# Two more norms of each MLP moved into the attention block before it, and the second block's first q taken one group earlier

## The chip, the cores and the metric

The kernel runs on one core of a Trainium2 chip. The metric is the device time of one execution in microseconds (us). The core's engines work from queues of their own, in program order, and meet at semaphores: TensorE (PE in the profile, PEld for its weight loads), VectorE (DVE), ScalarE (ACT), GpSimd (POOL) and SyncE (SP), which here only issues DMAs.

## The reference, cut to what matters

```python
x = x + tanh(g_xattn) * xattn(_layernorm(x), ctx)
x = x + tanh(g_ffn)   * moe(_layernorm(x))          # 8 experts, top 2

def xattn(xx, ee, ...):
    x = _ln(xx, ln1)
    x = x + mha(x, x, a1...)      # causal mask after the softmax
    x = _ln(x, ln2)
    return x + mha(x, ee, a2...)  # keys and values from the context

def mha(x, y, ...):
    xn, yn = _ln(x, lnx), _ln(y, lny)
    q, k, v = xn @ wq, yn @ wk, yn @ wv              # 16 heads of 32
    a = softmax(q k^T / sqrt(32))
    x_out = x + (a v) @ li1_w + li1_b
    h = gelu(_ln(x_out, ln3) @ li2_w + li2_b)        # 128 -> 512
    return x_out + h @ li3_w + li3_b
```

x is 64 x 128 x 128 (batches, tokens, channels), the context 64 x 77 x 64, all float32. The norm meant in the title is `_ln(x_out, ln3)`, with which each MLP begins.

## The kernel before, in words

**Stages.** The 64 batches are 16 groups of 4 (`G`, `BG`). Five stages follow one another, each over all groups: attention block 1 (`attention`, name "a1"), its MLP (`mlp`), attention block 2 ("a2"), and `finale`, which holds the second MLP, the gate and the routed experts. The first three are one block of instructions for every engine; `finale` is a second one, which no engine enters before all engines have left the first. Its first DMAs (the experts' weights, then the rows of x) are issued there.

**An attention block** runs in chunks: chunk n is 4 heads of one group, 64 chunks in all (`CHUNKS`). PE computes scores, DVE takes their maxima (L813), ACT the exponentials and their sums (L660), DVE the reciprocals (L830), POOL scales by them (`scale`, L1052), PE transposes (`turn`, L495), DVE takes these out of PSUM (L822, L826), PE multiplies by v (`values`, L517), DVE takes the result (`normalise`, L838), PE projects it (`project_out`, L532) and DVE adds it to the residual (`residual`, L846). Between these stand the "pieces": the transposes and the products for q, k and v of the next group, each with a PSUM bank that has to be taken before it is used again. The order of every engine is written out by hand in these functions. After the last chunk, each engine has some written-out lines in `program`, here called the tail; the last four projections go to one bank and are added by one instruction (L976).

**An MLP** runs group after group. For group g, DVE makes statistics of x_out (`stats3` L172, `aggr3` L179, `variance3` L185), POOL takes the power -1/2 (`power`, L200) and DVE applies it (`norm3`, L192); PE transposes (`turn`, L209), ACT takes that, PE does the first product (`li2`, L1155), ACT the Gelu, PE the second product (`li3`, L1169), and DVE adds the residual (`outcome`, L1262). The MLP's norms run `LEAD` = 4 groups ahead. Groups 0 and 1 have theirs inside the attention block's last chunks (`front_step`); groups 2 and 3 have theirs at the start of the MLP's own program. In round g of the first MLP DVE further normalises what comes out (`stats_y` to `norm_y`), with one power on POOL for both norms, and in its last four rounds the norms ahead are those that attention block 2 needs for its groups 0 and 1.

**The hand-over to block 2.** In the MLP's last rounds PE also does block 2's first pieces and the first scores. `take_first` is DVE's taking of the first q out of PSUM (L799), `first_maxima` the first four maxima. Both stand in DVE's last round. The four v pieces of the first group are taken by DVE (L802) after that round.

```python
if g > 1:
    nc.vector.wait_ge(self.zT_mm, g - 1)            # norm3: buffer z[g % 2] free
...
if same:                                            # piece: bank used before
    eng_, n = taken(g, same[-1])
    pe.wait_ge(taken_sem[eng_], n)
```

## Time and profile before

| | |
|---|---|
| three runs | 1870.81, 1871.35, 1879.85 us, median 1871.35 |
| profiled execution | 1869.89 us, its span 1868.1 us, mean granted TensorE clock 0.942 |
| PE, PEld | 1654.1 us busy (89%), 1237.5 us (66%) |
| DVE, ACT, POOL | 1380.2 us (74%), 1182.5 us (63%), 1116.9 us (60%) |
| attention block 1 | from the start to about 589 us |
| first MLP | to about 727 us |
| attention block 2 | to about 1274 us |
| second MLP, gate, experts | to the end |

A share of the whole span says little here, since the stages have different limits. What matters for this change are three seams: the end of attention block 1, the change from the first MLP to block 2, and the end of block 2. There one reads the rows in order of time: for each instruction its start, its length, and in brackets how long its engine had been idle and which engine ended that. The granted clock is given as a share of 2.4 GHz: 1.00 is the upper of its two levels, 0.50 is 1.2 GHz.

### The profile page before, as it was taken

The page shows a single profiled execution, that of the slowest core. Times are in us where ns is not written, and L with a number is a line of the kernel's source. Part 1 is how long each engine was busy: PE and PEld are TensorE (multiplying, and loading weights), DVE is VectorE, ACT ScalarE, POOL GpSimd, SP SyncE. Part 2 cuts the span into 40 slices and gives each one's busy share as a digit, 9 for nine tenths or more (in the row PEclk, how much of TensorE's full clock was granted, in tenths as well). Part 3 has the DMA queues.
Part 4 walks back from the last instruction along what each step waited for, and adds up shares of the span by engine and source line. Part 5 has one row for each costly group of instructions (what it writes and reads, how often), then busy time and mean ns, then how long its engine had stood idle before and what let it go on. Part 6 is the DMA issues. An engine that isn't in the chain of part 4 may idle for free. (4 is left out here: it accounts for less than half of the span.)

```text
span 1868.1 us, 47845 instructions
## 1 busy us (share of the span) xinstructions
PE 1654.1 (89%) x16440; PEld 1237.5 (66%) x16440; DVE 1380.2 (74%) x4197; ACT 1182.5 (63%) x5362; POOL 1116.9 (60%) x1152
## 2 busy tenths in 40 slices
PE   6899999999977998899999999987989497899960
PEld 3566666666656774567676767665767497889960
DVE  5898999988885776688888888874775475465662
ACT  3888788887874443678787878763544265566640
POOL 3888888888653565556555565532227267760476
PEclk9999999999998997899999999988989699899995
DMA  3000000080000000000000000004001133342342
GB/s 102 13 8 13 8 13 8 8 224 2 2 2 1 1 1 4 3 5 4 6 4 6 4 5 2 2 2 125 28 24 60 40 96 100 107 130 75 99 126 74
DMA packets 116110, 71.75 MB, mean 38 GB/s; under 512 B 18720, under 2 KB 109856, under 8 KB 115872
## 3 DMA queue, kind: packets, MB, share of 16 engines
q1 hardware_dynamic: 98656, 47.59, 9.3%
q0 software_dynamic: 8192, 16.79, 3.1%
q10 hardware_dynamic: 9024, 4.33, 0.9%
q8 instruction: 134, 2.20, 0.5%
q14 instruction: 104, 0.85, 0.2%
HBM read 36.16 MB, written 32.51 MB: 37 GB/s over the span
## 5 line engine op out<-in xcount | busy, mean ns | idle before, releaser
L660 ACT ACTIVATE s_e<-bank,a_nmax 128x128 f32<-128x128 f32 (+1 forms) x2048 | 674.7, 373 | 221.4 <-DVE a_nmax L813 221.2
L1052 POOL TENSOR_TENSOR s_e<-s_e,a_rden 128x512 f32<-128x512 f32 (+1 forms) x512 | 443.1, 869 | 353.1 <-DVE a_rden L830 350.2
L660 ACT ACTIVATION_READ_ACCUMULATOR s_e<-bank,a_nmax 128x1 f32 x2048 | 477.8, 233 | 0.0
L495 PE MATMUL bank<-ident,s_e 128*128 128x128 f32 (+1 forms) x2048 | 330.1, 286 | 50.6 <-POOL s_e L1052 50.2
L495 PEld LDWEIGHTS bank<-ident,s_e 128*128 128x128 f32 (+1 forms) x2048 | 235.5, 146 | 203.1 <-POOL s_e L1052 119.4
L813 DVE TENSOR_REDUCE a_nmax<-bank 128x4 f32<-128x512 f32 (+1 forms) x512 | 283.4, 575 | 9.2 <-PE bank L481 8.8
L1756 ACT ACTIVATE f_he<-bank,f_w 128x128 f32<-128x128 f32 x608 | 173.5, 369 | 98.4 <-PE bank L1664 96.9
L826 DVE COPY s_eT<-bank 77x512 f32<-77x512 f32 x256 | 174.5, 682 | 54.7 <-PE bank L495 50.4
L822 DVE TENSOR_TENSOR s_eT<-bank,later 128x512 f32<-128x512 f32 x256 | 175.7, 686 | 48.0 <-PE bank L495 44.2
L2095 POOL DMA_INDIRECT f_h<-y_slots,f_slot_no x128 | 127.7, 998 | 113.2 <-DMA y_slots<-f_y 74.6
L1664 PE MATMUL bank<-f_xT,f_w 128*128 128x128 f32 x1216 | 166.3, 281 | 12.0 <-issue 10.0
L2083 POOL DMA_INDIRECT x_slots<-xo,f_slot_no x128 | 131.4, 1027 | 68.6 <-issue 68.6
L1676 PE MATMUL bank<-f_w,f_he 128*128 128x128 f32 x1216 | 164.4, 279 | 0.3 <-ACT f_he L1756 0.3
L1664 PEld LDWEIGHTS bank<-f_xT,f_w 128*128 128x128 f32 x1216 | 152.5, 197 | 14.2 <-issue 11.4
L481 PEld LDWEIGHTS bank<-s_k,s_q 32*128 32x128 f32 x4096 | 129.2, 190 | 46.2 <-ACT s_q L640 22.1
L481 PE MATMUL bank<-s_k,s_q 32*128 32x128 f32 (+1 forms) x4096 | 151.1, 285 | 6.2 <-DVE s_q L799 5.4
L1676 PEld LDWEIGHTS bank<-f_w,f_he 128*128 128x128 f32 x1216 | 151.5, 196 | 0.7 <-ACT f_he L1756 0.5
L453 PE MATMUL bank<-zT,a_wq 128*128 128x512 f32 x256 | 140.8, 633 | 1.3 <-ACT zT L631 1.3
L517 PE MATMUL bank<-s_eT,s_v 128*32 128x128 f32 (+1 forms) x4096 | 139.6, 277 | 0.0
L532 PE MATMUL bank<-a_li,s_wide 128*128 128x128 f32 x1024 | 136.8, 278 | 0.2 <-DVE s_wide L838 0.2
L532 PEld LDWEIGHTS bank<-a_li,s_wide 128*128 128x128 f32 x1024 | 126.7, 195 | 0.5 <-DVE s_wide L838 0.5
L517 PEld LDWEIGHTS bank<-s_eT,s_v 128*32 128x32 f32 (+1 forms) x4096 | 105.0, 110 | 16.2 <-issue 1.8
(180 smaller groups left out, 2735.2 us busy)
## 6 DMA issues: line engine op xcount, KB each, us to landing
f_x<-x_slots SPq DMA_DIRECT2D x152, 64.0 KB
y_slots<-f_y SPq DMA_DIRECT2D x152, 64.0 KB
x_slots<-zeros SPq DMA_DIRECT2D x1, 4608.0 KB, 29.2
s_xin<-in_x SPq DMA_DIRECT2D x16, 256.0 KB, 2.9
f_xin<-in_x SPq DMA_DIRECT2D x16, 256.0 KB, 2.8
out<-xr ACTq DMA_DIRECT2D x16, 256.0 KB
x_slots<-zeros SPq DMA_DIRECT2D x1, 3072.0 KB, 13.2
x_slots<-zeros SPq DMA_DIRECT2D x1, 2048.0 KB, 27.4
```

The source lines that it names most:

```text
L481: last = nc.tensor.matmul(ps_s[j][:, bcols(b, keys)], q[g % 2][head_rows(j), c, bcols(b)], k[g % 2][head_rows(j), at:at + keys], start=Tru ...
L495: last = nc.tensor.transpose(ps_t[j % 2][0:keys, bcols(b)], e[:, j, b, :], w.ident[:, :])
L517: last = nc.tensor.matmul(ps_o[head_rows(j), bcols(b)], v[g % 2][:, b, h * HEAD_D:(h + 1) * HEAD_D], eT[:, h % (2 * HPC), bcols(b)], start ...
L532: last = nc.tensor.matmul(bank[:, bcols(b)], oT[g % 2][:, c, bcols(b)], aw.li1[:, c, :], start=(c == 0), stop=(c == HC - 1))
L660: last = nc.scalar.activation(e[:, j, b, :], ps_s[j][:, b * keys:b * keys + keys], ACT.Exp, bias=nmax[:, j, b:b + 1], accum_out=den[:, n % ...
L813: nc.vector.tensor_reduce(nmax[:, j, :], s, axis=AX.X, op=ALU.max, negate=True).then_inc(maxed, 1)
L822: nc.vector.tensor_tensor(dst.rearrange("t (b s) -> t b s", s=SEQ), ps_t[j % 2][:, :].rearrange("t (b s) -> t b s", s=SEQ), over_batches(w ...
L826: nc.vector.tensor_copy(dst, ps_t[j % 2][0:keys, :]).then_inc(turned_out, 1)
L1052: nc.gpsimd.tensor_tensor(e[:, j, :, :], e[:, j, :, :], by, ALU.mult).then_inc(e_scaled, 1)
L1664: last = nc.tensor.matmul(ps_he[p][:, f * P:(f + 1) * P], w1[i % 4][:, f * P:(f + 1) * P], xT[p][:, :], start=True, stop=True)
L1676: last = nc.tensor.matmul(ps_ye[i % 3][:, 0:C], he[i % 2][:, f, :], w2[i % 4][:, f * C:(f + 1) * C], start=(f == 0), stop=(f == FC - 1))
L1756: last = nc.scalar.activation(he[i % 2][:, f, :], ps_he[i % 2][:, f * P:(f + 1) * P], ACT.Relu, bias=w1[i % 4][:, FF + f:FF + f + 1])
```

## The change

Groups 2 and 3 get their norms at the end of the attention block before, in both blocks: the statistics of group 2 at the end of chunk 62 and the rest up to the variance at the end of chunk 63, its norm in the tail; all of group 3 in the tail. POOL's two powers go to both sides of its last `scale`. The loops over groups 2 and 3 at the MLPs' starts are gone. `take_first` moves from DVE's round 15 to round 14, after that round's variances; `first_maxima` stays in round 15 as the text of the program has it.

```diff
-                for g, begin in ((0, CHUNKS - 8), (1, CHUNKS - 5)):
+                for g, begin in ((0, CHUNKS - 8), (1, CHUNKS - 5), (2, CHUNKS - 2)):
                     if n == begin:
                         front.stats3(g)
                     if n == begin + 1:
                         front.aggr3(g)
                         front.variance3(g).then_inc(front.var, 1)
                     if n == begin + 2:
-                        dve.wait_ge(front.rstd_done, g + 1)
-
-                        dve.wait_ge(proj, (G - 2 + g) * NP + Z + 1)
-                        front.norm3(g)
+                        front_norm(g)
+
+            def front_norm(g):
+                dve.wait_ge(front.rstd_done, g + 1)
+                if g < 2:
+
+                    dve.wait_ge(proj, (G - 2 + g) * NP + Z + 1)
+                front.norm3(g)
...
                 normalise(CHUNKS - 2)
+                front_norm(2)
                 residual(CHUNKS - HC - 1)
+                front.stats3(3)
                 normalise(CHUNKS - 1)
+                front.aggr3(3)
+                front.variance3(3).then_inc(front.var, 1)
                 dve.wait_ge(li1_done, CHUNKS)
                 dve.wait_ge(res_done, G)
                 x = w.xo[:, cols(G - 1)]
                 nc.vector.tensor_tensor(x, ps_s[0][:, :], x, ALU.add).then_inc(xo_done, BG)
+                front_norm(3)
                 if not self_attn:
                     dve.wait_ge(xo_done, CHUNKS)
-                    dve.wait_ge(front.z_done, 2)
+                    dve.wait_ge(front.z_done, 4)
...
                     chunk(n)
+                front.power(3, 0, BG)
                 scale(CHUNKS - 1, 3)
+                front.power(4, 0, BG)
...
-            for g in range(2, LEAD):
-                front.stats3(g)
-                front.aggr3(g)
-                front.variance3(g).then_inc(front.var, 1)
-                dve.wait_ge(front.rstd_done, g + 1)
-                front.norm3(g)
             for g in range(G):
                 ahead_stats(g + LEAD)
                 outcome(g)
                 front.aggr3(g + LEAD)
-                if g == G - 1:
-                    behind.take_first()
...
+                if g == G - 2:
+                    behind.take_first()
                 if g == G - 1:
                     behind.first_maxima()
...
-            for n in range(2, LEAD):
-                front.power(n + 1, 0, BG)
```

The last loop left out is POOL's in `mlp`; the same two loops over groups 2 and 3 leave `finale`, on DVE and on POOL.

DVE before, in block 1's tail, from the last reciprocal but one on (`a_rden` are the reciprocals, `s_eT` the transposed exponentials, `s_wide` what `normalise` writes, `xo` the residual, `a1f_st`, `a1f_mv`, `a1f_veps` the MLP norm's statistics):

```order
L830 RECIPROCAL a_rden<-a_den 128x4 [waits a1_exped]
L822 TENSOR_TENSOR s_eT<-bank,later 128x512 [waits a1_turned]
L846 TENSOR_TENSOR xo<-bank,xo 128x128 [waits a1_li1_done]
L822 TENSOR_TENSOR s_eT<-bank,later 128x512 [waits a1_turned]
L838 COPY s_wide<-bank 128x512 [waits a1_valued]
L846 TENSOR_TENSOR xo<-bank,xo 128x128 [waits a1_li1_done]
L838 COPY s_wide<-bank 128x512 [waits a1_valued]
L976 TENSOR_TENSOR xo<-bank,xo 128x512 [waits a1_res_done,a1_li1_done]
L172 BN_STATS a1f_st<-xo 128x6 [waits a1_xo_done]
L172 BN_STATS a1f_st<-xo 128x6 x3
L179 BN_AGGR a1f_mv<-a1f_st 128x2 [waits a1f_stats]
```

DVE in the same place now, from the same reciprocal on:

```order
L179 BN_AGGR a1f_mv<-a1f_st 128x2 [waits a1f_stats]
L179 BN_AGGR a1f_mv<-a1f_st 128x2 x3
L185 TENSOR_SCALAR a1f_veps<-a1f_mv 128x4 [waits a1f_aggr]
L830 RECIPROCAL a_rden<-a_den 128x4 [waits a1_exped]
L822 TENSOR_TENSOR s_eT<-bank,later 128x512 [waits a1_turned]
L846 TENSOR_TENSOR xo<-bank,xo 128x128 [waits a1_li1_done]
L822 TENSOR_TENSOR s_eT<-bank,later 128x512 [waits a1_turned]
L838 COPY s_wide<-bank 128x512 [waits a1_valued]
L192 TENSOR_SCALAR z<-xo,a1f_mv,a1f_rstd 128x128 [waits a1f_zT_mm,a1f_rstd_done]
L192 TENSOR_SCALAR z<-xo,a1f_mv,a1f_rstd 128x128 x3
L846 TENSOR_TENSOR xo<-bank,xo 128x128 [waits a1_li1_done]
L172 BN_STATS a1f_st<-xo 128x6 [waits a1_xo_done]
```

Group 2's aggregates and variance now stand ahead of the last reciprocal, its norm and group 3's statistics ahead of the last `normalise`.

POOL before, at the end of block 1's program and the start of the MLP's (`s_e` are the exponentials that `scale` multiplies, `a1f_rstd` is what `power` writes):

```order
L1029 TENSOR_TENSOR xr<-xr,a_li3b 128x512
L1052 TENSOR_TENSOR s_e<-s_e,a_rden 128x512 [waits a1_recip] x4
L1324 TENSOR_TENSOR xr<-xr,xo 128x512 [waits a1_xo_done,a1_xr_done]
L200 TENSOR_TENSOR a1f_rstd<-a1f_veps,minus_half 128x4 [waits a1f_var] x2
L1324 TENSOR_TENSOR xr<-xr,xo 128x512 [waits a1_xo_done,behind_loaded]
```

POOL in the same place now:

```order
L1061 TENSOR_TENSOR s_e<-s_e,a_rden 128x512 [waits a1_recip] x3
L200 TENSOR_TENSOR a1f_rstd<-a1f_veps,minus_half 128x4 [waits a1f_var]
L1061 TENSOR_TENSOR s_e<-s_e,a_rden 128x512 [waits a1_recip]
L200 TENSOR_TENSOR a1f_rstd<-a1f_veps,minus_half 128x4 [waits a1f_var]
L1329 TENSOR_TENSOR xr<-xr,xo 128x512 [waits a1_xo_done,a1_xr_done]
```

A power now stands between the third and the fourth scale of the last chunk, and waits for DVE's variance. Block 2 has the same two changes.

DVE before, in the MLP's rounds 14 and 15 (`s_q` is what `take_first` writes, `s_xin` holds the outcome, then its norm; the first `z` is of block 2's group 1):

```order
L1303 TENSOR_SCALAR a1f_veps<-a1f_mv 128x4 [waits a1m_aggr_of_y]
L1253 TENSOR_SCALAR z<-xr,a1f_mv,a1f_rstd 128x128 [waits a1f_zT_mm,a1f_rstd_done]
L1253 TENSOR_SCALAR z<-xr,a1f_mv,a1f_rstd 128x128 x3
L1282 TENSOR_SCALAR s_xin<-s_xin,a1f_mv,a1f_rstd 128x128 [waits a1m_mult2]
L1282 TENSOR_SCALAR s_xin<-s_xin,a1f_mv,a1f_rstd 128x128 x3
L1238 BN_STATS a1f_st<-s_yin 77x6 [waits ctx_loaded1]
L1238 BN_STATS a1f_st<-s_yin 77x6 x3
L1262 TENSOR_TENSOR s_xin<-bank,xr 128x512 [waits a1m_yhat_done,a1m_res_done,a1m_down]
L179 BN_AGGR a1f_mv<-a1f_st 128x2 [waits a1f_stats]
L179 BN_AGGR a1f_mv<-a1f_st 128x2 x3
L799 TENSOR_SCALAR s_q<-bank,a_bq 128x512 [waits a2_proj]
```

DVE in the same place now:

```order
L1306 TENSOR_SCALAR a1f_veps<-a1f_mv 128x4 [waits a1m_aggr_of_y]
L799 TENSOR_SCALAR s_q<-bank,a_bq 128x512 [waits a2_proj]
L1264 TENSOR_SCALAR z<-xr,a1f_mv,a1f_rstd 128x128 [waits a1f_zT_mm,a1f_rstd_done]
L1264 TENSOR_SCALAR z<-xr,a1f_mv,a1f_rstd 128x128 x3
L1293 TENSOR_SCALAR s_xin<-s_xin,a1f_mv,a1f_rstd 128x128 [waits a1m_mult2]
L1293 TENSOR_SCALAR s_xin<-s_xin,a1f_mv,a1f_rstd 128x128 x3
```

`s_q` is now written between round 14's variances and the norm that waits for POOL's power.

## Rows read from the trace of the kernel before

**Rows 1.** The page's first line.

```profile
span 1868.1 us, 47845 instructions
```

**Rows 2.** Busy time by stretch; the first line names the columns.

```profile
core 0: us, PE busy (x) PEld busy (x) DVE busy (x) ACT busy (x) POOL busy (x), PEclk, DMA share, GB/s
...
593.80:598.20 4.40, 4.35 (x9) 2.26 (x10) 3.21 (x13) 1.28 (x2) 2.24 (x2) 0.50 0.02 6
...
604.00:719.60 115.60, 113.51 (x674) 84.42 (x674) 89.08 (x401) 47.35 (x72) 74.11 (x55) 1.00 0.01 2
...
728.60:745.20 16.60, 16.60 (x24) 4.98 (x20) 6.98 (x20) 8.11 (x37) 4.88 (x4) 0.50 0.02 5
```

**Rows 3.** In order of time, block 1's tail: start, us, instruction, [idle before].

```profile
574.44 0.17 DVE L830 RECIPROCAL a_rden<-a_den 128x4 f32<-128x4 f32 x1
...
574.69 1.04 POOL L1052 TENSOR_TENSOR s_e<-s_e,a_rden 128x512 f32<-128x512 f32 x1 [0.40 <-DVE a_rden L830]
...
592.68 1.12 DVE L192 TENSOR_SCALAR z<-xo,a1f_mv,a1f_rstd 128x128 f32<-128x128 f32 x4 [1.13 <-POOL a1f_rstd L200]
...
593.85 1.11 PE L209 MATMUL bank<-ident,z 128*128 128x128 f32 x4 [4.48 <-DVE z L192]
...
599.89 3.73 PE L1169 MATMUL bank<-a_li,s_wide 128*128 128x128 f32 x32
```

**Rows 4.** In order of time, norm steps of groups 0, 1 and 2.

```profile
522.95 0.37 DVE L179 BATCH_NORM_AGGREGATE a1f_mv<-a1f_st 128x2 f32<-128x6 f32 x4
...
523.36 0.17 DVE L185 TENSOR_SCALAR a1f_veps<-a1f_mv 128x4 f32<-128x4 f32 x1
...
540.50 0.86 DVE L172 BATCH_NORM_STATS2 a1f_st<-xo 128x6 f32<-128x128 f32 x4
...
541.28 0.16 DVE L830 RECIPROCAL a_rden<-a_den 128x4 f32<-128x4 f32 x1
...
591.63 1.02 POOL L200 TENSOR_TENSOR a1f_rstd<-a1f_veps,minus_half 128x4 f32<-128x4 f32 x1 [14.68 <-DVE a1f_veps L185]
```

**Rows 5.** In order of time, PE in the MLP's second round.

```profile
606.76 0.64 PE L209 MATMUL bank<-ident,z 128*128 128x128 f32 x4
...
607.24 3.60 PE L1155 MATMUL bank<-zT,a_li 128*128 128x512 f32 x8
...
610.67 3.73 PE L1169 MATMUL bank<-a_li,s_wide 128*128 128x128 f32 x32
```

**Rows 6.** In order of time, from the MLP to block 2.

```profile
719.55 1.02 PE L453 MATMUL bank<-zT,a_wq 128*128 128x512 f32 x2
...
719.82 1.65 POOL L200 TENSOR_TENSOR a1f_rstd<-a1f_veps,minus_half 128x8 f32<-128x8 f32 x1 [0.59 <-DVE a1f_veps L1303]
...
721.33 0.52 ACT L644 ACTIVATE s_k<-bank,a_bk 128x308 f32<-128x308 f32 x1 [4.59 <-PE bank L457]
...
726.65 2.01 PE L481 MATMUL bank<-s_k,s_q 32*128 32x77 f32 x32 [5.37 <-DVE s_q L799]
...
728.68 1.63 DVE L813 TENSOR_REDUCE a_nmax<-bank 128x4 f32<-128x308 f32 x4 [0.68 <-PE bank L481]
...
732.62 0.69 DVE L802 TENSOR_TENSOR s_v<-bank,a_bv 77x512 f32<-77x512 f32 x1
...
735.54 3.69 PE L460 MATMUL bank<-a_wv,s_yT 64*77 64x512 f32 x4
```

**Rows 7.** In order of time, block 2's tail and the finale's start.

```profile
1254.64 0.86 DVE L813 TENSOR_REDUCE a_nmax<-bank 128x4 f32<-128x308 f32 x2 [0.72 <-PE bank L481]
...
1262.32 0.70 POOL L1052 TENSOR_TENSOR s_e<-s_e,a_rden 128x308 f32<-128x308 f32 x1 [0.54 <-DVE a_rden L830]
...
1268.19 0.69 DVE L838 COPY s_wide<-bank 128x512 f32<-128x512 f32 x1 [0.75 <-PE bank L517]
...
1272.87 0.69 DVE L976 TENSOR_TENSOR xo<-bank,xo 128x512 f32<-128x512 f32 x1 [3.99 <-PE bank L532]
...
1294.03 0.75 DVE L1804 SCALAR_TENSOR_TENSOR f_x_next<-f_y,tanh,f_xin 128x512 f32<-128x512 f32 x1 [7.45 <-DMA f_xin<-in_x]
```

More of the change, by code:

```diff
@@ L2004, in combine @@
                     last.then_inc(summed, 1)
-            for g in range(2, LEAD):
-                front.stats3(g)
-                front.aggr3(g)
-                front.variance3(g).then_inc(var, 1)
-                dve.wait_ge(rstd_done, g + 1)
-                front.norm3(g)
             for g in range(G):
@@ L2098, in _ @@
             residual(0)
-            for n in range(2, LEAD):
-                front.power(n + 1, 0, BG)
             nc.gpsimd.iota(expert_no[:, :, :], pattern=[[0, MAX_NB], [1, EXPERTS]], base=0, channel_multiplier=0,
```

## The prediction

> **What bounds the kernel now.** I read the page first, then busy time by stretch, then the instructions in order of time at the three seams. The sum is made against the profiled execution, 1869.89 us, of which 1868.1 us is the span [rows 1] and 1.79 us lies around it; the median of the runs shown, 1871.35 us, is 1.46 us above that execution. By stretch, the first MLP after its opening is PE's: busy 113.51 of 115.60 us at a granted clock of 1.00 [rows 2]. So whatever is saved ahead of its first second-product is carried on to its end, because order and work of the rounds stay as they are. The loops of the attention blocks are not touched up to chunk 62. What can change lies in the seams.
>
> At the end of block 1 PE stood idle for 4.48 us, up to 593.85, and what ended that was DVE's norm of group 2 [rows 3]. Its last projection had thus ended at 589.37; the next second product began at 599.89 [rows 3], 10.52 us later. Part of that is clock: from 593.80 to 598.20 the granted clock was 0.50, its lower level of 1.2 GHz, after the idle time [rows 2]. Between MLP and block 2, PE waited 5.37 us, up to 726.65, for the first q out of DVE [rows 6], and afterwards was busy 16.60 of 16.60 us at a clock of 0.50 [rows 2]. At the end of block 2 there is nothing of this kind to win: the finale's DVE waits 7.45 us, up to 1294.03, for rows of x [rows 7], whose DMAs are issued only once every engine has left the block.
>
> **First seam: what goes.** With groups 2 and 3 normed early, PE can go from the last projection straight to group 2's transposes. In a round at full clock, transposes to second product take 610.67 - 606.76 = 3.91 us [rows 5]. 10.52 - 3.91 = 6.6 us go. What is late next is nothing on DVE: its add of the last projections and group 3's norm (1.12 us [rows 3]) fit under those 3.91 us.
>
> **First seam: what comes.** Group 2's statistics stand at the end of chunk 62. A chunk with such statistics shows its next reciprocal 541.28 - 540.50 = 0.78 us after they began [rows 4]; POOL's scale, PE's transposes and the rest of chunk 63 follow that reciprocal, so I take all 0.78 (bounds 0 and 0.86). At the end of chunk 63 the aggregates and the variance precede the last reciprocal, and the power precedes the last scale. Before, the reciprocal began at 574.44 and the scale at 574.69, 0.25 us later [rows 3]. Now the aggregates begin where the reciprocal did; the variance ends 523.36 + 0.17 - 522.95 = 0.58 us after they begin [rows 4]; the hand-over to POOL takes 0.08 us (574.44 + 0.17 to 574.69); the power takes 1.02 us [rows 4]. The scale begins 1.68 us after, not 0.25: 1.43 us late. Queued behind it are PE's last transposes, and behind these the projection, the values and everything up to the MLP. Together 2.2 us. Group 2's norm and group 3's statistics stand ahead of DVE's last `normalise`, but in this block PE has the MLP's first product to do in between, so they cost nothing here; without that cover they cost up to 1.12 + 0.78 = 1.9 us. POOL's second power delays only its own residual, which is not needed before the second product. Net of the first seam: -6.6 + 2.2 = -4.4 us.
>
> **Second seam.** PE ends the q product at 719.55 + 1.02 = 720.57, and DVE's next norm waits for POOL's power until 719.82 + 1.65 = 721.47 [rows 6]. A taking of this size is 0.69 us [rows 6], so it fits into that wait, to about 721.3, at no cost. The scores then wait for k, which ACT has at 721.85 [rows 6]: they begin 4.75 us earlier than at 726.65. But DVE's order holds the next steps back. The maxima still stand behind round 15's variance; they had waited 0.68 us for the scores [rows 6], and DVE is 0.7 us ahead for the taking that left this round: 728.68 - 0.68 - 0.7 = 727.3, 1.4 us earlier. The first v is taken after that round, at about 732.62 - 0.7 = 731.9 [rows 6]. The third v product needs the bank that this empties: 732.65. Before, the four passes of the second and third v began at 735.54 and lasted 3.69 us [rows 6], so the third began at 737.4. That gate moves by 4.7 us, and what follows it (k, q, v, k, then the next group's transposes) is a row of PE work at the clock of before. I take -4.7; the ends are -1.4 (only the maxima's shift) and -11 (full clock, below).
>
> Here the row says that PE, busy all the time from 728.60 to 745.20, stayed at 0.50 [rows 2]. The Trainium skill, page "TensorE: Matmul & The Clock Gate", Part 1, says that the throttled clock is the default and that sustained activity releases it. By that rule PE, which now comes into this stretch with a shorter pause, would run it at full clock, and the sum would be rival B's; the trace of before does not agree, since work alone did not lift the clock here.
>
> **Third seam.** The same tail, without the MLP behind it in the same program. The scale and PE's transposes come 1.43 us late, as above. The statistics at chunk 62's end cost between 0 and 0.78; DVE there waited 0.72 us for the scores [rows 7], so I take 0. The last projections wait for `normalise`, and DVE, which now has 1.9 us more ahead of it, had 0.75 us idle just before it [rows 7] and about as much before the step ahead: 0.2 late (bounds 0 and 1.15). After the final add at 1272.87 [rows 7] comes group 3's norm, 1.12 us, before DVE may leave the block. 1.43 + 0.2 + 1.12 = 2.7 us, and all of it delays the DMAs of the finale. Nothing is won back there: DVE's two norms left out of the finale's start lay under the wait of 7.45 us for these DMAs.
>
> **The clock in the tails.** PE now pauses longer before its last transposes of each block. A pause was followed by 4.4 us at 0.50 [rows 2], and the same four transposes took 1.11 us there [rows 3] and 0.64 at full clock [rows 5]. I put down 1.0 us for both tails (bounds 0 and rival D).
>
> **Sum.** -4.4 - 4.7 + 2.7 + 1.0 = -5.4 us; 1869.89 - 5.4 = 1864.5. Half a microsecond is added since the shown runs lie somewhat above the profiled one: 1865.0 us.
>
> **Rivals.** B, the fill of block 2 at full clock: the old stretch from 737.4 to 745.20 halves to 3.9 us and begins at 732.65, so its end moves by 8.65 us, and up to 11 if the level holds further. 1869.9 - 4.4 - 8.65 + 2.7 + 1.0 = 1860.5, down to 1858. For it: less idle time on PE ahead of the fill. Against: PE still has to wait for the bank of the first v and for the maxima, and the level once lost did not come back.
>
> C, the early q does not do what it says: the scores are early, but ACT's exponentials and its takings between them hang on the maxima, and only their 1.4 us is won. 1869.9 - 4.4 - 1.4 + 2.7 + 1.0 = 1867.8. Against it: PE did not wait at all from 728.60 on [rows 2], so it, not ACT, set the pace.
>
> D, slower: the delayed last transposes drop the clock, and it stays at 0.50 through both tails. Block 1's tail was 589.37 - 575.73 = 13.6 us, block 2's 1272.87 - 1263.02 = 9.9 us [rows 3, 7]; at 1.11/0.64 = 1.7 times that is about 17 us more, 1.0 of it counted: 1880.6. It decides from 6.4 us on, that is some 9 us at the lower level; half of it gives 1872. Against: after the pause at 593.85 the level was back after 4.4 us of such work.
>
> **How the numbers follow.** Forecast 0.58, own range 1862 to 1867.5; B 0.18; C 0.18; D 0.06. A measurement tells from no change about 0.5%: below 1862.0 is faster, above 1880.7 slower. Faster: B's 0.18 and 0.12 of the forecast's lower end, 0.30. Slower: half of D, 0.03. The rest, 0.67, is no change by that measure, though most of it lies on the fast side. The range of 8 in 10 goes from B's middle to above C: 1857.5 to 1870.5.
>
> **What would show it.** In the changed profile: no wait of PE for DVE's norm between block 1's last projection and the MLP's second transposes, with a clock of 1.00 there; POOL's last scale of chunk 63 starting some 1.7 us after the reciprocal's old place; the first scores of block 2 waiting for k or for nothing; the maxima right behind round 15's variance; the clock of the 30 us behind them, which separates the forecast from B; the finale's first DMA about 2.7 us later after block 2's last scale of chunk 62. The prediction is wrong if the tails cost more than 5 us, if rounds of the MLP do not carry the gain, or if the fill of block 2 does not move with the third v.

## The result, and the profile after

The changed kernel takes 1868.45 us (median of 20 runs, 1864.04 to 1877.97). The kernel before, run in turn with it on the same chip, takes 1879.82 us (median of 20 runs, 1868.55 to 1883.26). The ratio is 0.9956, with a 95% interval of 0.9943 to 0.9969: 8.3 us faster (10.7 to 5.8). The ratio goes with the means, 1877.80 and 1869.43 us; the medians lie 11.4 us apart, since most runs of before lie in the upper part of its spread. The forecast of 1865.0 us was 3.5 us too low, and its range of 1857.5 to 1870.5 held the time. What was held likeliest, no measurable difference, did not come true: the difference is small, but it was measured.

The three runs shown of before were no fair picture of it. Two of the three and the profiled execution of 1869.89 us lie at the lower end of what the same kernel does; 15 of its 20 runs take over 1875 us. The profiled execution of after, 1872.99 us, lies above its own median. Laid side by side, the two first profiles would say that the change costs 3 us. So both kernels were profiled a second time (before: 1881.49 us, after: 1868.05 us).

The page of after begins so:

```profile
span 1871.3 us, 47845 instructions
...
PE 1661.1 (89%) x16440; PEld 1243.8 (66%) x16440; DVE 1377.9 (74%) x4197; ACT 1181.7 (63%) x5362; POOL 1117.6 (60%) x1152
```

The instructions are as many as in [rows 1]; PE's busy time grew by 7 us over the first profile; the mean granted clock is 0.940, against 0.942.

**By stretch.** In all 18 traces taken the loop of block 1 (maxima of chunk 2 to those of chunk 60) takes 486.0 to 486.1 us and that of block 2 (chunk 4 to chunk 60) 442.9 to 443.0 us. Most of what moves is at the seams. The table gives three stretches, each the difference of two start times of the trace (outcome n is DVE's outcome of the MLP's round n, so outcome 0 is the first). A goes from the first maxima of block 1's chunk 60 to the MLP's third outcome, B from its last outcome to the first maxima of block 2's chunk 4, C from the first maxima of block 2's chunk 63 to the finale's first DMA.

| kernel (profiled execution, us) | A | B | C |
|---|---|---|---|
| before, first profile (1869.89) | 80.99 | 59.09 | 19.43 |
| before, second profile (1881.49) | 85.77 | 65.37 | 20.81 |
| after, first profile (1872.99) | 81.20 | 53.84 | 25.87 |
| after, second profile (1868.05) | 80.11 | 53.45 | 27.25 |
| s1, block 1's tail only (1870.76) | 79.68 | 59.24 | 19.52 |
| s2, early first q only (1871.43) | 86.58 | 53.73 | 20.77 |
| s3, block 2's tail only (1890.20) | 86.23 | 65.53 | 27.40 |
| s12, all but block 2's tail (1859.27) | 79.69 | 53.42 | 19.34 |

Over all traces that have the one or the other form of a seam (for A, with the bias products in a row, as in before), A is 84.56 us in the old form (9 traces, 80.99 to 86.58) and 80.17 in the new one (4 traces, 79.68 to 81.20); B is 62.93 (10 traces, 58.96 to 65.55) against 53.83 (8 traces, 53.42 to 54.40); C is 19.93 (8 traces, 19.31 to 20.86) against 26.38 (4 traces, 24.99 to 27.40). The differences are -4.4, -9.1 and +6.4 us, in sum -7.1, inside the interval of the measured ratio.

The table leaves out two stretches that spread as much as a seam, in kernels with and without the change. From the first maxima of block 2's chunk 60 to those of chunk 63 it is 23.8 to 27.7 us (27.58 in the first profile of before at a mean clock of 0.73, 23.78 in s12's at 0.97), and from the finale's first DMA to the end 592.6 to 596.9 us. A single profile's time holds these too: in s12's the first of them is some 4 us shorter than in those of s1 and s2, though none of the three edits those chunks.

**The first seam.** After, in order of time, from the last reciprocal of block 1 to the MLP's second first-product, columns as in [rows 3]:

```profile
575.04 0.37 DVE L179 BATCH_NORM_AGGREGATE a1f_mv<-a1f_st 128x2 f32<-128x6 f32 x4
...
575.52 0.17 DVE L830 RECIPROCAL a_rden<-a_den 128x4 f32<-128x4 f32 x1
575.69 1.02 POOL L200 TENSOR_TENSOR a1f_rstd<-a1f_veps,minus_half 128x4 f32<-128x4 f32 x1 [0.72 <-DVE a1f_veps L185]
...
576.68 1.04 POOL L1061 TENSOR_TENSOR s_e<-s_e,a_rden 128x512 f32<-128x512 f32 x1
577.78 1.12 PE L495 MATMUL bank<-ident,s_e 128*128 128x128 f32 x4 [1.64 <-POOL s_e L1061]
...
592.11 0.60 PE L209 MATMUL bank<-ident,z 128*128 128x128 f32 x4
...
592.55 3.60 PE L1166 MATMUL bank<-zT,a_li 128*128 128x512 f32 x8
...
595.98 3.73 PE L1180 MATMUL bank<-a_li,s_wide 128*128 128x128 f32 x32
...
601.94 1.71 PE L115 MATMUL bank<-a_b,a_li 128*128 128x1 f32 x8
...
603.51 1.09 PE L209 MATMUL bank<-ident,z 128*128 128x128 f32 x4
...
604.39 5.88 PE L1166 MATMUL bank<-zT,a_li 128*128 128x512 f32 x8
```

The MLP's transposes at 592.11 wait for nothing, where [rows 3] had 4.48 us for DVE's norm, and the second product begins 3.87 us later. PE now waits 1.64 us for the last scale (L495 at 577.78). And the last two rows took 1.09 and 5.88 us, against 0.64 and 3.60 in [rows 5]: the clock fell during the row of small products for block 2's biases (L106 to L115, from 599.55 to 603.65). In the second profile of before the same thing happened, after the old pause of 4.48 us:

```profile
593.53 1.11 PE L209 MATMUL bank<-ident,z 128*128 128x128 f32 x4 [4.48 <-DVE z L192]
594.44 6.08 PE L1155 MATMUL bank<-zT,a_li 128*128 128x512 f32 x8
600.35 3.73 PE L1169 MATMUL bank<-a_li,s_wide 128*128 128x128 f32 x32
...
606.31 1.87 PE L115 MATMUL bank<-a_b,a_li 128*128 128x1 f32 x8
608.04 1.09 PE L209 MATMUL bank<-ident,z 128*128 128x128 f32 x4
608.93 5.66 PE L1155 MATMUL bank<-zT,a_li 128*128 128x512 f32 x8
...
768.15 1.14 PE L495 MATMUL bank<-ident,s_e 128*77 128x128 f32 x4 [4.08 <-POOL s_e L1052]
```

Against this execution the gain is there (A is 85.77 and 81.20); against the first profile, in which the clock held behind those products [rows 5], it seems lost again.

**The clock by stretch.** After, columns as in [rows 2]: up to the last of the bias products, behind that, from MLP to block 2, in block 2's first chunks, and in its tail:

```profile
592.10:602.30 10.20, 10.20 (x65) 8.17 (x63) 4.81 (x24) 3.35 (x5) 0.12 (x1) 0.99 0.01 2
602.30:609.10 6.80, 6.80 (x17) 4.12 (x17) 2.92 (x12) 1.97 (x3) 4.01 (x3) 0.51 0.00 0
716.00:731.50 15.50, 10.62 (x74) 5.85 (x73) 14.19 (x61) 6.28 (x25) 9.52 (x7) 1.00 0.03 7
762.50:780.00 17.50, 17.31 (x238) 11.56 (x242) 15.59 (x46) 13.53 (x78) 9.93 (x14) 1.00 0.03 6
1257.80:1267.90 10.10, 9.39 (x89) 7.99 (x90) 3.76 (x12) 0.60 (x1) 0.66 (x1) 0.51 0.01 2
```

and before, second profile, block 2's fill and its first chunks:

```profile
731.00:759.00 28.00, 26.87 (x76) 11.14 (x80) 9.84 (x33) 10.91 (x43) 7.47 (x7) 0.50 0.01 3
767.50:786.50 19.00, 18.34 (x107) 11.05 (x110) 8.29 (x21) 7.02 (x35) 6.93 (x10) 0.50 0.02 5
```

After has full clock up to 731.5, falls in the fill behind, and has it back from 762.5 on; before was at 0.50 from 725 (first profile) or 729 (second) on, and in the second profile again for 19 us from 767.5.

**The second seam.** After, in order of time:

```profile
720.02 0.75 DVE L799 TENSOR_SCALAR s_q<-bank,a_bq 128x512 f32<-128x512 f32 x1 [0.87 <-PE bank L453]
721.39 1.13 PE L481 MATMUL bank<-s_k,s_q 32*128 32x77 f32 x32 [0.70 <-ACT s_k L644]
...
726.59 0.17 DVE L1306 TENSOR_SCALAR a1f_veps<-a1f_mv 128x4 f32<-128x4 f32 x1
726.66 1.62 DVE L813 TENSOR_REDUCE a_nmax<-bank 128x4 f32<-128x308 f32 x4
...
731.38 1.27 DVE L802 TENSOR_TENSOR s_v<-bank,a_bv 77x512 f32<-77x512 f32 x2
732.11 1.99 PE L460 MATMUL bank<-a_wv,s_yT 64*77 64x512 f32 x2 [1.90 <-DVE s_v L802]
...
758.68 1.14 PE L495 MATMUL bank<-ident,s_e 128*77 128x128 f32 x4 [2.19 <-POOL s_e L1061]
```

The first q is taken at 720.02, the scores wait 0.70 us for k, the maxima stand right behind the variance, and the third v product waits for the bank that the first v leaves at about 732. PE's last row here, the first transposes of block 2's chunk 1, waited 2.19 us for POOL, against 4.08 in both profiles of before (the row at 768.15 above is that of the second). But in the second profile of after it waited 4.08 us again.

**The third seam.** After, in order of time, from block 2's last reciprocal to the finale's first DMA:

```profile
1256.61 0.17 DVE L830 RECIPROCAL a_rden<-a_den 128x4 f32<-128x4 f32 x1
1256.78 1.01 POOL L200 TENSOR_TENSOR a2f_rstd<-a2f_veps,minus_half 128x4 f32<-128x4 f32 x1 [0.94 <-DVE a2f_veps L185]
1257.76 0.70 POOL L1061 TENSOR_TENSOR s_e<-s_e,a_rden 128x308 f32<-128x308 f32 x1
1258.51 1.14 PE L495 MATMUL bank<-ident,s_e 128*77 128x128 f32 x4 [1.95 <-POOL s_e L1061]
1259.44 1.91 PE L532 MATMUL bank<-a_li,s_wide 128*128 128x128 f32 x8
...
1272.59 0.69 DVE L984 TENSOR_TENSOR xo<-bank,xo 128x512 f32<-128x512 f32 x1 [3.50 <-PE bank L532]
1274.88 0.39 SPq L1549 DMA_DIRECT2D f_w_all<-in_W  x1
```

PE waits 1.95 us (0.57 in both profiles of before) for the last scale. Then the clock is 0.51 for 10.1 us (last row of the clock table): eight projections take 1.91 us instead of the 1.06 of before's first profile. From the last scale to the final add it is 14.83 us, against 1272.87 - 1262.32 = 10.55 in [rows 7] and 12.15 in the second profile. From that add to the first DMA it is 2.29 instead of 1.20 us: group 3's norm.

### The profile page after: what moved, and what is told of

It is laid out like the page before. It is cut to its first block and busy times, and to the rows that moved or that the text cites. A ratio compares the mean times of both kernels' runs of the same rounds, so it can differ in the third digit from the quotient of the medians.

```text
span 1871.3 us, 47845 instructions
## 1 busy us (share of the span) xinstructions
PE 1661.1 (89%) x16440; PEld 1243.8 (66%) x16440; DVE 1377.9 (74%) x4197; ACT 1181.7 (63%) x5362; POOL 1117.6 (60%) x1152
## 5 line engine op out<-in xcount | busy, mean ns | idle before, releaser
L495 PE MATMUL bank<-ident,s_e 128*128 128x128 f32 (+1 forms) x2048 | 331.3, 287 | 50.9 <-POOL s_e L1061 50.5
L495 PEld LDWEIGHTS bank<-ident,s_e 128*128 128x128 f32 (+1 forms) x2048 | 236.7, 147 | 203.2 <-POOL s_e L1061 120.2
L1667 PE MATMUL bank<-f_xT,f_w 128*128 128x128 f32 x1216 | 167.4, 282 | 10.1 <-issue 8.0
```

The costliest lines, as they stand in the source:

```text
L495: last = nc.tensor.transpose(ps_t[j % 2][0:keys, bcols(b)], e[:, j, b, :], w.ident[:, :])
L1667: last = nc.tensor.matmul(ps_he[p][:, f * P:(f + 1) * P], w1[i % 4][:, f * P:(f + 1) * P], xT[p][:, :], start=True, stop=True)
```

## The experiments

Theory 1: the instructions move as worked out, the gain and the loss sit at the three seams, and the clock behind each pause decides their size. Theory 2: the seams cancel out, and the difference measured is the spread of executions. Times are medians; "before" in each set is the kernel before on the same chip in the same rounds.

**One seam at a time.** s1 (block 1's tail and the MLP's start), s2 (the early first q), s3 (block 2's tail and the finale's start) and s12 (s1 and s2) each take over part of the change. The edits, in short:

```diff
 # s1, s12: group 2 and 3 early in block 1 only
-for g, begin in ((0, CHUNKS - 8), (1, CHUNKS - 5)):
+for g, begin in ((0, CHUNKS - 8), (1, CHUNKS - 5)) + (((2, CHUNKS - 2),) if self_attn else ()):
...
 # s2, s12
-                if g == G - 1:
-                    behind.take_first()
...
+                if g == G - 2:
+                    behind.take_first()
...
 # s3: block 2 only
+for g, begin in ((0, CHUNKS - 8), (1, CHUNKS - 5)) + (() if self_attn else ((2, CHUNKS - 2),)):
```

> Only block 1's tail and the first MLP's start are changed (groups 2 and 3 normed early); the first q and block 2 with the finale are as before. Theory 1 (the instructions move as worked out, and what the clock does behind them takes part of it away): the second product of group 0 begins about 4 us earlier (against before in the same order of time), the seam is worth -4.4 us where the clock of the MLP's first rounds stays at 1.00, and about -0.5 to -1 where it falls at the bias products; time 1 to 4.4 us below before. Theory 2 (the seams give nothing in sum, the measured difference is the spread of executions): no difference, ratio 0.9995 to 1.0005.

> Only the taking of the first q moves from DVE's round 15 to round 14; both blocks' tails are as before. Theory 1: the first maxima 1.4 us earlier, the second and all later ones of block 2 4.7 us earlier, carried to the end: ratio about 0.9975. If the fill of block 2 runs at full clock, up to -11 us. Theory 2: no difference, ratio 0.9995 to 1.0005.

> Only block 2's tail and the finale's start are changed (groups 2 and 3 normed early). Theory 1: the finale's first DMA comes 2.7 us later after block 2's last scale of chunk 62 if the clock holds in the tail, and 6.4 us later if it stays at 0.50 there as in the changed kernel's trace; slower by 2.7 to 6.4 us, ratio 1.0014 to 1.0035. Theory 2: no difference, ratio 0.9995 to 1.0005.

> Block 1's tail and the early first q changed, block 2's tail and the finale as before: the whole change without its third seam. Theory 1: 2.7 to 6.4 us faster than the whole change, so ratio against before 0.992 to 0.9945. Theory 2: the same as the whole change, ratio 0.9956.

Measured against 1878.45 us: s1 1868.75 us, ratio 0.9958 (0.9934 to 0.9982); s2 1871.85 us, 0.9962 (0.9942 to 0.9982); s3 1888.74 us, 1.0041 (1.0021 to 1.0062); s12 1861.43 us, 0.9923 (0.9894 to 0.9952). Theory 2 falls: three seams, each measurable, two won and one lost. In us they are -7.9, -7.1, +7.7, and -14.5 for the first two together. In the middle s1 and s2 gave more than expected and s3 cost a little more than the worst that was expected, but all three intervals reach into what was expected. The change is s12 spoilt by its third part.

**Second looks at both kernels.**

> The kernel before once more, for a second trace. Theory 1: the first profile of it (1869.89 us) did not lose 3.3 us to the clock behind the bias products, most executions do; this one, if it lies near the median of 1878 us, loses it there, and the rest in the fill of block 2 and in the finale, at a clock of 0.50. Rival: the difference to 1878 us is spread evenly over the whole execution.

> The changed kernel once more, for a second trace. Theory 1: as in its first trace outcome 1 comes some 13 to 14 us after outcome 0 (clock at 0.50 behind the bias products), and the tail of block 2 from the last scale to the finale's first DMA takes 16 to 18 us at a clock of 0.50, against 11.75 us in the kernel before. Rival: the two losses were an accident of the one execution, and are 10.8 and 13 us here.

Measured: 1881.49 and 1868.05 us. Of the 11.6 us between the two profiles of before, 4.8 lie in A and 6.3 in B (table); the loops are equal, and the other stretches (start -0.7, chunk 60 to 63 of block 2 -1.8, C +1.4, finale +1.7) nearly cancel out. So this good execution of before differs from this common one mainly at places that the change touches. In after both losses came again: outcome 1 came 12.47 us after outcome 0, and the last scale to the first DMA took 18.36 us (16.07 and 2.29).

**The row of bias products.** s0d is before, s12pd is s12p (below), afterd is the changed kernel, each with the small products for block 2's biases spread over the first four rounds, and the foldings that need them later:

```diff
-                if g == 0:
-                    bias_products(nc, a2, a2.vecs, fold, fold, "qk", biases)
-                    bias_products(nc, a2, a2.vecs, fold, fold, "up", biases)
-                if g == 3:
+                if g < HC:
+                    bias_products(nc, a2, a2.vecs, fold, fold, "qk", biases, g)
+                    bias_products(nc, a2, a2.vecs, fold, fold, "up", biases, g)
+                if g == 6:
```

> The kernel before with only the 12 small bias products spread as in s12pd_bias_spread. Theory 1: where the kernel before loses 3.3 us by a fall of the clock behind these products, as the traces of s2 and s3 show and its first profile did not, this is won: ratio about 0.998 to 0.9985, and fewer executions in the upper part of its spread. Rival: no difference, 0.9995 to 1.0005.

> As s12p_power_early, and the 12 small bias products for block 2 (one column each) no longer stand together behind the first second-product, but three behind each of the first four, with their foldings on DVE later. Theory 1 (the row of small products lets the clock fall, which costs 3.3 us in round 0 to 1): clock 1.00 through the first rounds, outcome 1 comes 3 us earlier against outcome 0 than in s1 and s12, ratio another 0.0015 to 0.002 lower. Rival (the clock falls there for another reason, such as what came before): the fall stays or moves, no gain.

> The changed kernel with only the 12 small bias products spread over the first four rounds. Theory 1: outcome 1 comes about 8.2 us after outcome 0 instead of 12.5 to 14.1 (of it 1.0 to 1.5 us are products that now stand in later rounds), so 3 to 5 us faster than the changed kernel, ratio against before 0.992 to 0.9945. Rival (the clock falls a little later instead): 0.9945 to 0.996.

Measured: s0d 1871.04 us against 1877.90, 0.9967 (0.9945 to 0.9988); s12pd 1859.40 us, 0.9915 (0.9892 to 0.9939), beside s12p's 0.9925; afterd 1868.69 us against 1877.88, 0.9948 (0.9927 to 0.9969). In all three traces outcome 1 comes 8.24 us after outcome 0, against 10.78 to 14.12 with the row; some 1.2 us of that are products that now lie in later rounds (outcome 1 to 15 is 111.8 us in s0d and 110.6 in before). s12pd, by stretch, from the MLP's first transposes without a wait through four rounds, and two of its rows:

```profile
590.70:625.00 34.30, 34.30 (x208) 26.07 (x208) 21.98 (x102) 13.97 (x21) 14.91 (x11) 1.00 0.00 1
```

```profile
598.72 0.38 PE L115 MATMUL bank<-a_b,a_li 128*128 128x1 f32 x2
...
599.43 3.60 PE L1171 MATMUL bank<-zT,a_li 128*128 128x512 f32 x8
```

PE is busy for all of the 34.30 us at a clock of 1.00. So it is the row of small products that the clock falls at, in 11 of the 14 traces that have it, in the kernel before as in the changed one; spread out, it does not fall. In s0d the time shows it. s12pd's time can't be told from s12p's, as their intervals overlap. In afterd the trace shows it (A is 76.09 us), but its time is not below the changed kernel's 1868.45; there the expectation missed. Its block 2 tail was nearly as dear as after's (C is 24.99).

**Why block 2's tail is dear.** s12p and s3p take s12 and s3 and move group 2's statistics one chunk forward and its power ahead of chunk 63's first scale:

```diff
-(2, CHUNKS - 2)
+(2, CHUNKS - 3)
...
-for g, at in ((0, CHUNKS - 6), (1, CHUNKS - 3)):
+for g, at in ((0, CHUNKS - 6), (1, CHUNKS - 3), (2, CHUNKS - 1)):
...
-                front.power(3, 0, BG)
                 scale(CHUNKS - 1, 3)
```

> As s3_block2_tail (only block 2's tail and the finale's start changed), but group 2's statistics, aggregates and variance each stand one chunk earlier, and its power stands ahead of chunk 63's first scale instead of ahead of its last one. Theory 1 (the power ahead of the last scale makes PE pause for some 2 us, the clock falls behind that pause and takes 4 to 5 us in the rest of the tail): PE's idle time before its last four transposes goes from about 2 us back to about 0.6, the clock is near 1.00 in the tail, the finale's first DMA comes 1 to 3 us later after the last scale than in the kernel before, instead of 6 to 8; ratio against before 1.0005 to 1.002, against 1.0041 of s3. Rival (the added instructions as such, or the norm behind the final add, are the price): still about 1.004.

> As s12_without_block2_tail, with the same move of group 2's statistics and power in block 1's tail. Theory 1: the scale of chunk 63 comes 1.4 us earlier, PE pauses about 0.6 us less or more instead of 2.2, and the low clock in the tail (some 3 us lost) goes in most executions: another 1.5 to 4 us below s12 (ratio against before 0.990 to 0.9915). Rival (the pause is not what drops the clock): only the 1.4 us or nothing, ratio 0.9915 to 0.9925.

Measured against 1877.90: s3p 1.0039 (1.0017 to 1.0060), s12p 0.9925 (0.9898 to 0.9952). Both missed: nothing was won over s3 and s12. In s3p PE's wait ahead of the last four transposes was back at 0.61 us, but POOL's power now held up chunk 63's second scale (PE waited 1.05 us there), and the clock was at 0.50 in the tail all the same (C is 25.61).

s3front moves only what stands ahead of the last scale (group 2's statistics, aggregates, variance and power), s3late only work that can stand behind it:

```diff
 # s3front, POOL
+                if not self_attn:
+                    front.power(3, 0, BG)
                 scale(CHUNKS - 1, 3)
...
 # s3late, block 2 only; DVE (POOL's two powers stand behind its last scale)
                 normalise(CHUNKS - 2)
+                    front.stats3(2)
                 residual(CHUNKS - HC - 1)
+                    front.aggr3(2)
+                    front.variance3(2).then_inc(front.var, 1)
                 normalise(CHUNKS - 1)
+                    dve.wait_ge(front.rstd_done, 3)
+                    front.norm3(2)
+                    front.stats3(3)
+                    front.aggr3(3)
+                    front.variance3(3).then_inc(front.var, 1)
```

> On the kernel before, in block 2 only: group 2's statistics at the end of chunk 62, aggregates, variance and power ahead of the last scale (as in the changed kernel); its norm and all of group 3 stay in the finale. Theory 1a (what stands ahead of the last scale drops the clock in the tail): PE pauses some 2 us before its last four transposes, the clock stays at 0.50 for some 10 us of the tail, the finale's first DMA comes 5 to 7 us later after the last scores' maxima than in the kernel before; ratio 1.0025 to 1.004. Theory 1b (DVE's norm of group 2 and statistics of group 3 between the last takings do it): 1.4 us alone, ratio 1.0005 to 1.001.

> On the kernel before, in block 2 only: all of group 2's norm, and group 3's statistics, aggregates, variance and power, moved into block 2's tail, but every one of them behind the last scale, in DVE's waits for PE (group 3's norm stays in the finale). Theory 1a (only what stands ahead of the last scale drops the clock): the tail keeps its clock, the finale's first DMA is at the old place within 0.5 us, ratio 0.9995 to 1.0005. Theory 1b (DVE's added work behind the last scale does it): the clock stays at 0.50 in the tail, ratio 1.002 to 1.004.

Measured against 1880.33: s3front 1885.28 us, 1.0034 (1.0017 to 1.0051); s3late 1877.29 us, 0.9987 (0.9970 to 1.0005). So what is ahead of the last scale has nearly the whole price (C is 26.24 in s3front, 27.40 in s3), and what is behind it has none that can be measured (20.78). The tail of s3front, in order of time and by stretch:

```profile
1273.45 1.14 PE L495 MATMUL bank<-ident,s_e 128*77 128x128 f32 x4 [1.95 <-POOL s_e L1052]
1274.38 1.92 PE L532 MATMUL bank<-a_li,s_wide 128*128 128x128 f32 x8
...
1283.62 5.08 PE L532 MATMUL bank<-a_li,s_wide 128*128 128x128 f32 x32
```

```profile
1273.50:1285.00 11.50, 11.50 (x98) 9.93 (x99) 2.56 (x5) 1.19 (x2) 0.00 (x0) 0.50 0.01 1
```

The tail of s3late:

```profile
1264.51 0.76 PE L495 MATMUL bank<-ident,s_e 128*77 128x128 f32 x4 [0.57 <-POOL s_e L1063]
1265.07 1.92 PE L532 MATMUL bank<-a_li,s_wide 128*128 128x128 f32 x8
...
1271.97 3.84 PE L532 MATMUL bank<-a_li,s_wide 128*128 128x128 f32 x32 [0.23 <-DVE s_wide L838]
```

```profile
1264.50:1276.00 11.50, 11.07 (x124) 9.81 (x124) 6.47 (x29) 1.20 (x2) 2.02 (x2) 0.85 0.01 1
```

Behind a pause of 1.95 us the clock stays at 0.50 through 11.5 us of uninterrupted work; behind 0.57 us the mean is 0.85, and the last projections take 3.84 us instead of 5.08.

s3pow puts one power alone, whose result nothing reads, ahead of that scale; s3stat is s3late with the statistics back at the end of chunk 62:

```diff
 # s3pow, POOL
+                if not self_attn:
+                    nc.gpsimd.tensor_tensor(front.rstd[:, BG:2 * BG], front.veps[:, 0:BG], w.minus_half[:, 0:BG], ALU.pow)
                 scale(CHUNKS - 1, 3)
...
 # s3stat, DVE, at the end of chunk CHUNKS - 2
+                    front.stats3(2)
```

> The kernel before with one instruction more: in block 2 POOL takes a power of 4 columns, whose result nothing reads, directly ahead of chunk 63's last scale. No work of DVE is moved. Theory 2a (the pause of PE ahead of its last four transposes is enough to drop the clock for the tail): the pause goes from 0.57 to about 1.4 us, the tail from the last scale to the final add takes 14 to 16 us instead of 10.6 to 12.2, ratio 1.002 to 1.004. Theory 2b (it takes DVE's statistics, aggregates and variance as well): about 0.8 us later alone, ratio 1.000 to 1.001.

> As s3late, but group 2's statistics (four instructions of DVE, 0.86 us) stand at the end of chunk 62, as in the changed kernel; aggregates, variance and power stay behind the last scale. Theory 2a (only the pause ahead of the last transposes counts): as s3late, ratio 0.998 to 1.000, last scale to final add 10.6 to 12.2 us. Theory 2b (the statistics ahead of the last scores are enough): last scale to final add 14 to 16 us, ratio 1.002 to 1.003.

Measured against 1877.88: s3pow 1874.32 us, 0.9990 (0.9967 to 1.0013); s3stat 1877.78 us, 0.9999 (0.9980 to 1.0019). Neither costs anything that can be measured. s3pow was to lengthen PE's pause to about 1.4 us, and did not. In s3pow, in order of time and by stretch:

```profile
1263.80 0.70 POOL L1052 TENSOR_TENSOR s_e<-s_e,a_rden 128x308 f32<-128x308 f32 x1
1264.55 0.97 PE L495 MATMUL bank<-ident,s_e 128*77 128x128 f32 x4 [0.97 <-POOL s_e L1052]
```

```profile
1264.50:1276.00 11.50, 11.07 (x124) 9.84 (x124) 2.62 (x6) 1.19 (x2) 0.00 (x0) 0.85 0.01 1
```

The pause grew from 0.57 to 0.97 us only, as POOL had been idle for 0.54 us ahead of the scale [rows 7]; the clock's mean is the 0.85 of s3late. So neither the power nor the statistics alone brought the loss; it came where aggregates, variance, power and scale stood one behind the other, 1.38 us more of pause.

That the price comes through the length of this pause is not shown. s3, s3front, both profiles of after, s3late, s3stat and s3pow agree with it, but two traces do not. s3p had pauses of 1.05 and 0.61 us and nearly the same price (C is 25.61). afterd, with the changed kernel's own tail, had a pause of 2.06 us, and there the clock was back at full in the middle of the tail:

```profile
1252.65 1.14 PE L496 MATMUL bank<-ident,s_e 128*77 128x128 f32 x4 [2.06 <-POOL s_e L1062]
```

```profile
1256.80:1264.10 7.30, 6.94 (x92) 6.19 (x82) 3.76 (x16) 1.20 (x2) 1.01 (x1) 1.00 0.01 2
```

From its last scale to the final add it took 12.55 us, against 14.83 and 16.07 in the two profiles of after; from chunk 63's first maxima to that scale it was 10.15 us, against 8.75 and 8.89. Which steps are dear is shown, why the clock stays low behind them is open.

**The best version.** s12pd with block 2's tail as in s3late:

> s12pd_bias_spread with block 2's tail as in s3late: everything of the change that won, nothing of it ahead of block 2's last scale. Theory 1: at or a little below s12pd_bias_spread (1859.4 us), ratio 0.990 to 0.9915. Rival (the moved norms only paid while they delayed nothing): the same as s12pd within 0.5 us.

Measured: 1859.57 us, ratio 0.9899 (0.9872 to 0.9926) against 1877.88. That is 0.57 percentage points below the changed kernel, with intervals that do not meet; against s12pd (1859.40 us, six runs between 1858.61 and 1860.47) it is the same. The moved norms in block 2 win nothing that can be measured, even where they cost nothing.

## Why the prediction was right and wrong

- **What can be told from no change.** This step failed. The prediction held 0.67 for no measurable difference, since a measurement was to tell about 0.5% from none. The interval came out at 0.13% to either side, and the forecast's own -5.4 us is 0.29%. By that the forecast case itself belonged on the fast side, and the chance was wrong even for the sum as it stood.
- **The base.** This step failed too. The sum was made against an execution that was better than 19 of the 20 runs of before measured beside the change, and 0.5 us was added for it. In the seams it was the good case: A 80.99 (82.7 to 86.6 in the eight others), B 59.09 (64 to 65.6 in six of ten traces with the late q). The third run shown, 1879.85 us, was the sign of it and was not used. The Trainium skill, page "TensorE: Matmul & The Clock Gate", Part 1, says that the same kernel runs a different number of its products at the lower clock from one execution to the next. The traces agree: outcome 1 came 10.78 us after outcome 0 in one profile of before and 14.08 in the other.
- **First seam, -4.4 us: the steps were right, the match of the size is in part luck.** PE no longer waits for DVE; 592.11 to 595.98 is 3.87 us where 3.91 were forecast; the last scale begins 1.64 us behind the aggregates' start, forecast 1.68. In the mean of the traces block 1's final add comes 2.9 us later (forecast 2.2) and outcome 0 follows it 7.3 us sooner (forecast 6.6), which is -4.4 us; the time of s1 is -7.9 (-12.4 to -3.4). But the sum was made against the first profile of before, and against that A falls by only 0.8 us (80.17 to 80.99): the tail is 3.9 us longer than there, and round 0 to 1 is 2.1 us longer. The clause that the rounds carry the gain on held from outcome 2 on (102.7 us to outcome 15 in every trace with the products in a row), but not in round 0 to 1: there the first profile of before had full clock, 6 of the 8 other traces with the old tail and that row lost 1.7 to 3.3 us, and so did all those with the new tail.
- **Second seam, -4.7 us: the steps were right, the size was half.** Scores behind k (726.65 - 721.85 is 4.80 us earlier, not 4.75, which changes nothing), maxima behind the variance and 1.43 us earlier (forecast 1.4, against the last outcome), third v product at the taking of the first v, chunk 1's maxima 4.8 us earlier (forecast 4.7). What was left out is what comes behind them, 4.3 us more in the mean. Before spent a second stretch at 0.50 in the first chunks, 6.8 us in the first profile, 20.4 in the second. With the early q the maxima of chunk 4 come 26.0 to 26.9 us after those of chunk 1 in all eight traces; with the late q it is 26.9 to 28.7 us in four of ten and 32.0 to 33.4 in six. That lies between the forecast and the upper bound of -11, rival B, to which 0.18 was given. B's way was half right: the opening ran at full clock up to 731.5 us, the fill behind it did not. Why the later stretch is spared is open. PE's pause in front of chunk 1's transposes does not decide it: it is 4.08 us in four of the eight traces with the early q (after's second profile, s2, s12, s12pd), and in s0d, with the late q, it is 2.19 us and the later stretch is not spared (32.0 us).
- **Third seam, +2.7 us: wrong by 3.7.** The late scale was right in kind (8.75 us instead of 7.68 from the maxima to it), group 3's norm was 1.09 us (forecast 1.12). The term that failed is the clock in the tails, put at 1.0 us for both: from the last scale to the final add block 2's tail took 4.3 us more in the first profile of after than in the first of before, at 0.51 for 10.1 us, and 5.5 in the second. The bound of that term was rival D, and for block 2's tail D was nearly right; it got 0.06 since one pause, 4.48 us at 593.85, had been followed by a short stretch at 0.50. That was one row; the other traces show that the length of the stretch behind a pause cannot be read from one.
- **The sum.** -4.4, -4.7, +2.7 and +1.0 gave -5.4; the seams measured -4.4, -9.1 and +6.4 in the mean, clock included, together -7.1, and the times -8.3 (-10.7 to -5.8). The second seam gave 4.4 us more than its term, and the third cost 2.7 more than its own and the clock's, so the errors went against each other. Against the profile that the sum was made with, the same means are -0.8, -5.3 and +7.0, in sum +0.9. That 1868.45 us came out near 1865.0 is luck.

## What to carry to other kernels

Before a sum of a few us is made against a profile, see where in the spread of its kernel that profile lies, and price each seam by more than one execution where the clock can fall there. Work that is moved forward for a later stage belongs behind the last step that the matmul engine waits for: in block 2 group 2's norm cost nothing that could be measured behind the last scale, and its steps up to the power cost some 6 us ahead of it (s3front). And small products like the bias products here belong between large ones, not in a row.

## What the runs showed of the hardware

- PE can be busy without a gap, as the profile counts it, and stay at the lower clock: 11.50 of 11.50 us at 0.50 in s3front's tail. The Trainium skill, page "TensorE: Matmul & The Clock Gate", Part 1, says that sustained activity releases the throttle; this stretch does not agree, and s3late's nearly equal work, at 0.85 in the mean, does.
- At a row of 12 small products the clock fell from 0.99 to 0.51 in after's first profile, with PE busy 10.20 of 10.20 us before the fall and 6.80 of 6.80 behind it. It fell so in 11 of 14 traces; with three such products behind each of four rounds it fell in none of four.
- The same kernel, with loops equal within some 0.1 us, spreads over 15 us (1868.55 to 1883.26); by the traces it does so at the seams and in a few stretches beside them, in which the clock differs from one execution to the next. Full clock in the MLP's first rounds and the early q do not end that: s12pd's six runs lie within 2 us, but best's six within 6 and afterd's twelve within 15.
